# Two LayerNorms and the second layer's routing moved into the attention steps, group by group

### What is the reference?

```python
x = x + 0.5 * ffn(layernorm(x))               # x: 8 x 512 x 128, f32; 4,096 tokens
x = x + attn(layernorm(x))                    # 16 heads of 8; attn ends with a LayerNorm of its own:
                                              #   out = ctx @ wo + bo + x;  (out - mu) * rsqrt(var + eps) * gamma + beta
x = x + 0.5 * ffn(layernorm(x))
# ffn: logits = x @ router_w.T (64 experts); softmax; top 8, renormalised;
#      each expert takes its first 64 tokens (in order): silu(x@wg) * (x@wu) @ wd, weighted, summed per token;
#      plus a shared expert: silu(x@sg) * (x@su) @ ws_down
```

### What was edited?

Both LayerNorms and the residual sum run group by group inside the steps: the first LayerNorm of a group in the step numbered 2 modulo 4, the residual sum and the statistics of the next one in the step after it, its normalisation in the step after that, into z_sb instead of xn_sb. Transposes and logits of groups 0 to 3 stand in the last two steps; the other groups follow. DVE, not ACT, copies the transposes; SP, not ACT, stores the normalised tokens. The loops of SP, GpSimd, DVE and ACT over the steps are written out; TensorE's stays. The maxima go to rows 72 and 73, and both products read 72 and 74 rows where they read 126 and 128, so that the query stacks are no longer filled with zeros; the ring of V is filled with ones once. In the loop over pairs of experts the first copy of sums goes ahead of a match.

```diff
-    MR = P - 2
+    MR = NR                                   # NR = 72
@@ GpSimd
-                for i in range(NBUF):
-                    ins = pool.memset(q_st[i][:, :], 0.0)
...
+                pool.memset(v_all, 1.0).then_inc(s_vini, 1)
...
+                for t in range(3, NT):
+                    n = t - 4
+                    split(t, t % NBUF)
+                    if t + 1 < NT:
+                        center(t + 1, (t + 1) % NBUF)
+                    if n >= 5 and n % GT == 1:
+                        z_rstd((n - 5) // GT)
+                    if n >= 6 and n % GT == 2:
+                        z_gamma((n - 6) // GT)
+                    if n >= 7 and n % GT == 3:
+                        token_rstd(ffns[1], (n - 7) // GT)
@@ DVE
+                def z_var(g):
+                    for t in range(g * GT, (g + 1) * GT):
+                        dve.wait_ge(a_zs, t + 1)
+                        dve.bn_aggr(mvz[:, t, :], statz[:, t, :]).then_inc(a_za, 1)
...
+                def x_add(g):
...
+                    dve.tensor_tensor(xs, xs, z, ALU.add).then_inc(a_fin, 1)
...
+                def xT_copy(g):
...
+                    wait(dve, f.xtp, g + 1)
+                    wait(dve, f.xns[g % 2], 16 * (g // 2 + 1))
+                    dve.tensor_copy(xT_all[:, g * GT * P:(g + 1) * GT * P], bank[g % 2][:]).then_inc(f.xts.sem, 1)
...
+                for n in range(NT):
...
+                        if p == 0 and n >= 6 and n % GT == 2:
+                            z_var((n - 6) // GT)
+                        if p == 1 and n >= 8 and n % GT == 0:
+                            neg_mean(ffns[1], (n - 8) // GT)
...
+                        if p == 3 and n >= 6 and n % GT == 2:
+                            z_neg_mean((n - 6) // GT)
+                        if p == 3 and n >= 7 and n % GT == 3:
+                            x_add((n - 7) // GT)
...
+                        if p in (5, 6) and n >= 7 and n % GT == 3:
+                            x_stats((n - 7) // GT, 2 * (p - 5), 2 * (p - 4))
...
+                        if p == 7 and n >= 7 and n % GT == 3:
+                            x_var((n - 7) // GT)
+                        if n == NT - 2 and p == 1:
+                            xT_copy(0)
...
+                        if n == NT - 1 and p == 1:
+                            xT_copy(2)
+                            scored(1)
+                            routed(0)
...
+                z_var(NG - 1)
+                xT_copy(6)
+                z_neg_mean(NG - 1)
+                routed(5)
+                scored(6)
+                x_add(NG - 1)
+                x_stats(NG - 1, 0, GT)
+                x_var(NG - 1)
+                routed(6)
+                neg_mean(ffns[1], NG - 1)
+                xT_copy(7)
+                scored(7)
+                routed(7)
@@ ACT
+                        if tau in (9, 11, 13, 15) and n >= 6 and n % GT == 2:
+                            z_norm(n - 6 + (tau - 9) // 2)
+                        if tau in (4, 6, 8, 10) and n >= 8 and n % GT == 0:
+                            x_norm(n - 8 + (tau - 4) // 2)
+                        if n == NT - 1 and tau in (6, 14):
+                            route_exps(ffns[1], tau // 8, tau // 8)
@@ TensorE
-                    rows = slice(0, P)
+                    rows = slice(0, MR + 2)
...
+                        if not mid and (n, tau) in ((NT - 2, 10), (NT - 1, 2), (NT - 1, 10)):
+                            g = 2 * (n - (NT - 2)) + tau // 8
+                            transposes(ffns[1], g, g % 2)
+                            logits(ffns[1], g - 1, (g - 1) % 2)
```

More of the change, by code:

```diff
@@ L151, in macaron_kernel @@
         den_r = [carve(GT) for _ in range(2)]
-        lists = carve(2 * NT * E)
+        xT_r = [carve(GT * P) for _ in range(2)]
+        gT = [carve(2 * P) for _ in range(2)]
+        hT = [carve(2 * P) for _ in range(2)]
+        sil = [carve(2 * F) for _ in range(2)]
+        assert used[0] <= 2 * H * P
+        lists = carve(2 * NT * E, 2 * H * P)
         key = lists[:, 0:NT * E // 2].bitcast(BF16)
@@ L396, in ffn @@
                         expert_weights(c)
[L397 to L402, removed]
                 def store_base(g, r):
@@ L504, in step, with store_tokens @@
                         ctx_load(n - 1, (r - 1) % NBUF)
[L505 to L510, removed]
+                def store_tokens(g):
+                    f = ffns[1]
+                    wait(sp, f.xn, g + 1)
+                    sp.dma_start(xw_dram[1].rearrange("(i p) c -> p i c", p=P)[:, g * GT:(g + 1) * GT, 0:D],
+                                 z_sb[:, g * GT * P:(g + 1) * GT * P].rearrange("p (i d) -> p i d", i=GT))\
+                      .then_inc(f.xns[g % 2].sem, 16)
+                for n in range(NT):
                     step(n, n % NBUF)
+                    if n >= 9 and (n - 9) % GT == 0:
+                        store_tokens((n - 9) // GT)
+                store_weights(ffns[1], 0, 0)
                 ctx_store(NT - 1, (NT - 1) % NBUF)
                 ctx_load(NT - 1, (NT - 1) % NBUF)
+                store_tokens(NG - 2)
+                for g in range(1, 5):
+                    store_weights(ffns[1], g, g % 2)
+                store_tokens(NG - 1)
+                for g in range(5, NG):
+                    store_weights(ffns[1], g, g % 2)
             ffn(ffns[0])
@@ L591, in ffn @@
                 pool.wait_ge(s_cst, 4)
[L592 to L599, removed]
+                if f.p == 0:
+                    for g in range(4):
+                        token_rstd(f, g)
+                    for g in range(NG - 1):
+                        if g + 4 < NG:
+                            token_rstd(f, g + 4)
+                        route_weights(f, g, g % 2)
+                    shared_mul(0, 0)
+                    route_weights(f, NG - 1, 1)
+                else:
+                    shared_mul(0, 0)
                 def gather(k):
@@ L694, in attention, with z_rstd, z_gamma @@
             def attention():
[L695 to L709, removed]
+                def z_rstd(g):
+                    tiles = slice(g * GT, (g + 1) * GT)
+                    pool.wait_ge(a_za, GT * (g + 1))
+                    pool.tensor_scalar(rstdz[:, tiles], mvz[:, tiles, 1], LN_EPS, None, ALU.add).then_inc(a_zve, 1)
+                    pool.wait_ge(a_zve, g + 1)
+                    pool.tensor_tensor(rstdz[:, tiles], rstdz[:, tiles], power[:, 0:GT], ALU.pow).then_inc(a_zrs, 1)
+                def z_gamma(g):
                     z = z_sb[:, g * GT * P:(g + 1) * GT * P].rearrange("p (i d) -> p i d", i=GT)
@@ L712, in attention @@
                     pool.tensor_tensor(z, z, gamma_sb[:].unsqueeze(1).to_broadcast([P, GT, P]), ALU.mult).then_inc(a_fin1, 1)
+                split(2, 2)
+                center(3, 3)
+                for t in range(3, NT):
[9 more added lines that the diff above has]
+                        token_rstd(ffns[1], (n - 7) // GT)
+                f = ffns[1]
+                z_rstd(NG - 2)
+                z_gamma(NG - 2)
+                route_weights(f, 0, 0)
+                token_rstd(f, NG - 2)
+                for g in range(1, 4):
+                    route_weights(f, g, g % 2)
+                z_rstd(NG - 1)
+                route_weights(f, 4, 0)
+                z_gamma(NG - 1)
+                token_rstd(f, NG - 1)
+                for g in range(5, NG):
+                    route_weights(f, g, g % 2)
             ffn(ffns[0])
@@ L737, in v_copy @@
                                   b, ALU.add).then_inc(a_read, 1)
-            def ffn(f):
[L740 to L771, removed]
@@ new lines, in neg_mean, with neg_max @@
+            def neg_mean(f, g):
+                tiles = slice(g * GT, (g + 1) * GT)
+                wait(dve, f.rs, g + 1)
+                dve.scalar_tensor_tensor(out=negm[:, tiles], in0=mv[:, tiles, 0], scalar=-1.0, in1=rstd[:, tiles],
+                                         op0=ALU.mult, op1=ALU.mult).then_inc(f.nb.sem, 1)
+            def neg_max(f, g, r):
+                lg = bank[2 + r][:, 0:GT * E].rearrange("p (j e) -> p j e", j=GT)
+                wait(dve, f.lg, g + 1)
+                wait(dve, f.ex, g - 1)
+                dve.tensor_reduce(m_r[r], lg, X, ALU.max, negate=True).then_inc(f.mx.sem, 1)
@@ new lines, in top @@
+            def top(f, g, r):
+                d = d_r[r].rearrange("p (j e) -> p j e", j=GT)
+                e = e_r[r].rearrange("p (j e) -> p j e", j=GT)
+                top = top_r[r].rearrange("p (j e) -> p j e", j=GT)
+                kk = key.rearrange("p (i e) -> p i e", e=E)
+                wait(dve, f.ex, g + 1)
+                for j in range(GT):
+                    dve.max(top[:, j, :], e[:, j, :]).then_inc(f.top.sem, 1)
+                for j in range(GT):
+                    wait(dve, f.top, g * GT + j + 1)
+                    dve.match_replace(d[:, j, :], top[:, j, :], e[:, j, :], 2.0).then_inc(f.rep.sem, 1)
+                wait(dve, f.w, g - 1)
```

(195 more changed lines are left out.)

139 lines of the change are left out of this document (59 added, 80 removed).

### What did one profiled run look like?

One profiled execution on the slowest core, in us unless ns is written; L12 is line 12 of the kernel. 1 busy time (PEld: TensorE's weight loads), 2 busy tenths in 40 slices (PEclk: granted clock), 3 DMA queues, 4 the chain that ended last, 5 costly groups with the idle time before them and its releaser, 6 DMA issues.

```text
span 884.3 us, 17025 instructions
## 1 busy us (share of the span) xinstructions
PE 676.9 (77%) x5060; PEld 313.2 (35%) x5121; DVE 609.2 (69%) x1562; ACT 461.1 (52%) x1060; POOL 400.7 (45%) x519
## 2 busy tenths in 40 slices
PE   4885665804799999999999999999970388567670
PEld 3643444502233333333333333333210264344440
DVE  4898544364878888888888888888713569854430
ACT  5752222201377777777777777777763675222220
POOL 5584778675432232232232232230005658477872
PEclk9996677555799999999999999999995559666765
DMA  6996443343434544544544544444110130544334
GB/s 186 258 230 189 80 69 63 42 107 73 71 68 90 98 84 92 96 80 93 96 80 93 94 81 94 93 80 96 26 47 6 41 85 19 168 74 71 66 41 110
DMA packets 233724, 80.26 MB, mean 91 GB/s; under 512 B 166888, under 2 KB 226440, under 8 KB 233608
## 3 DMA queue, kind: packets, MB, share of 16 engines
q1 hardware_dynamic: 212936, 64.94, 33.3%
q0 software_dynamic: 12288, 10.49, 7.9%
q10 hardware_dynamic: 8448, 4.20, 1.6%
HBM read 49.94 MB, written 31.49 MB: 92 GB/s over the span
## 4 chain that ended last, share of the span: by engine, by line
PE 46%; POOL 16%; issue 14%; DVE 11%; ACT 7%; DMA 4%; POOLq 0%; ACTq 0%; SPq 0%; DVEq 0%
PE psum L1459 14%; PE psum L1450 12%; PE psum L1437 10%; POOL sums L630 7%; ACT arena L1209 5%; POOL arena L605 4%; DMA sums<-sums_sb,sidx 2%; DVE arena L817 2%; PE psum L1255 1%; DVE arena L813 1%; PE psum L1413 1%; DMA arena<-dispatch_rows,arena 1%; ACT xn_sb L1086 1%; PE psum L1399 1%; PE psum L1332 1%
## 5 line engine op out<-in xcount | busy, mean ns | idle before, releaser
L990 DVE TENSOR_REDUCE arena<-psum 128x2 f32<-128x1024 f32 x256 | 308.6, 1220 | 53.0 <-PE psum L1437 50.0
L1209 ACT ACTIVATE arena<-psum 128x512 f32<-128x512 f32 x512 | 282.1, 600 | 115.6 <-PE psum L1450 105.5
L1437 PE MATMUL psum<-arena 126*128 126x512 bf16 x512 | 197.8, 393 | 9.3 <-DVE arena L990 5.1
L1450 PE MATMUL psum<-arena 128*128 128x512 bf16 x451 | 173.1, 387 | 7.1 <-ACT arena L1209 3.3
L1459 PE MATMUL psum<-arena 128*32 128x512 f32 x1024 | 136.2, 604 | 1.3 <-ACT arena L1200 1.3
L686 POOL CAST arena<-arena 128x256 bf16<-128x256 f32 x32 | 12.7, 396 | 264.5 <-issue 260.5
L630 POOL DMA_INDIRECT sums<-sums_sb,sidx x64 | 102.7, 1604 | 44.7 <-issue 20.6
L1450 PEld LDWEIGHTS psum<-arena 128*128 128x128 bf16 x512 | 50.6, 100 | 150.0 <-ACT arena L1209 122.4
L605 POOL DMA_INDIRECT arena<-dispatch_rows,arena x64 | 64.2, 1004 | 30.1 <-issue 18.3
L1322 PE MATMUL psum<-ident,arena 128*128 128x128 f32 x64 | 23.5, 382 | 53.4 <-DMA arena<-dispatch_rows,arena 53.0
L1437 PEld LDWEIGHTS psum<-arena 126*128 126x128 bf16 x512 | 49.5, 99 | 37.7 <-DVE arena L990 15.0
(11 more groups left out here) (139 smaller groups left out, 1132.5 us busy)
## 6 DMA issues: line engine op xcount, KB each, us to landing
arena<-qk_parts SPq DMA_DIRECT2D x128, 96.0 KB
ctx<-arena SPq DMA_DIRECT2D x32, 256.0 KB, 2.0
qk_parts<-arena SPq DMA_DIRECT2D x32, 192.0 KB, 3.8
dispatch_rows<-xn_sb ACTq DMA_DIRECT2D x16, 256.0 KB, 2.3
arena<-lists SPq DMA_DIRECT2D x16, 256.0 KB, 3.3
sums<-x_sb SPq DMA_DIRECT2D x16, 256.0 KB
arena<-qk_parts SPq DMA_DIRECT2D x64, 64.0 KB
arena<-ctx SPq DMA_DIRECT2D x64, 64.0 KB, 2.4
```

What stands on the lines that cost most here:

```text
L990: dve.tensor_reduce(mx_r[r % 2][:, 2 * p:2 * p + 2], src, X, ALU.max).then_inc(a_mx, 1)
L1209: act.activation(p_r[tau % NPB], bank[4 + tau % 2][:, :], ACT.Exp, scale=SCALE).then_inc(a_P, 1)
L1437: ins = pe.matmul(bank[tau % 4][:, :], heads(q_st[r], rows, g)[:, qt * P:(qt + 1) * P], heads(k_st[r], rows, g), start=True, stop=True)
L1450: pe.matmul(bank[4 + tau % 2][:, :], keys, heads(q_st[r], rows, g), start=True, stop=True)\
```

### How fast was the old version?

| | |
|---|---|
| median of 3 runs | 890.56 us (889.44 to 891.1) |
| profiled execution, its own time | 886.09 us |
| its span | 884.3 us |
| PE, DVE, ACT, POOL busy in the span | 676.9, 609.2, 461.1, 400.7 us |
| chain that ended last, by engine | PE 46%, POOL 16%, issue 14%, DVE 11%, ACT 7% |

### What was predicted before the run?

The prediction took the serial LayerNorms, residual and routing, 64 us between last projection and selection, as what the change shortens: 40 us less, 12 us longer attention, net 28, plus 1 us for the zero fill, giving 861 us, range 846 to 876.

### What happened to the run time?

Faster: a run takes 3.9% less time than it did.

The changed kernel takes 854.4 us, median of four runs (852.13 to 861.0), against 890.07 us (889.44 to 891.1) for the kernel before beside it: a ratio of 0.9614, 95% interval 0.9585 to 0.9643. The profiled execution took 853.64 us, its span is 851.9 us.

The account below looks back on a forecast made before the run.

Parts of the forecast that it names:

- The pass of the last group: After the last projection: only one group's LayerNorms and routing must follow, so selection starts 24 us later and not 64, 40 less.
- the estimated rest: Within the last group's pass: 4 us for the two inverse roots, 2 to 4 us for other groups' routing on DVE.
- The longer attention: In the attention steps: inserted normalisations, transposes and logits lengthen attention by 12 us, within 8 to 13.
- the share: In the attention steps: a third of 40 us inserted work (22 on ACT, 18 on DVE) falls outside idle time.
- The queue on DVE: Behind the last projection: other groups' routing queued on DVE takes 2 to 4 us before the selection.
- The zero fill: At the kernel's start: dropping the zero fill of the query stacks saves 1 us, unpriced by any row.
- The strongest way to the other side: In attention: all inserted work lands on the TensorE-ACT-DVE loop, 48 us against 40, kernel takes 899 us; slower 0.05.

### Why was the prediction right, and where it was not?

The prediction was 861 us, range 846 to 876; measured 854.4. The main cause is the one it named: from the last projection of attention to the selection of tokens the kernel needs 24.66 us and needed 64.19. Of the LayerNorms only the last group's two and the second normalisation of the group before it are still done behind the steps, and four groups are transposed, three scored and two routed inside them. With the maxima in rows 72 and 73, no zero fill and the loops written out, and everything else left behind the steps, the kernel took 884.66 us (ratio 0.9960); with the LayerNorms of seven groups in the steps as well 867.0 (0.9762); with that part of the routing there too 854.4 (0.9614). By these ratios, in 888 us, 17.6 us are the LayerNorms with the copies and stores that go along, 13.1 the routing and 3.5 the loops. The terms of the forecast came to 29 us less (40 - 12 + 1); the two profiled spans differ by 32.4 us and the medians by 35.7.

**The pass of the last group.** Predicted 24 us after the last projection, by the rows of the first group's pass; measured 24.66. The size held, and 40 us less was 39.53, but in part by luck: from the second normalisation to the reciprocal it took 10.3 us and not 12, and the estimated rest, the inverse roots and the queue on DVE, 9.4 us and not 6 to 8.

**The longer attention.** Predicted 12 us, as a third of the 40 us of inserted work, with some microseconds for transposes and logits. From the first context copy to the last projection it grew by 4.06 + 5.78 = 9.84 us, but not in the way that was argued. Four terms make it, to 0.1 us, the first three from kernels that differ in one part: the loops written out, not in the sum at all, -3.9 us (steps 13.20 us apart and not 13.36); the LayerNorms in the steps +5.45 us; transposes, logits and exponentials in the last two steps +2.39 us; and +5.78 us between the last context copy and the last projection. The step that failed is the share: the LayerNorms cost a seventh of 40 us, not a third. ACT and DVE had idle time in the stretch from 400 to 650 us (64.7 and 41 of 250 us before), and most of the work fell into it. What it does cost depends on the place: with the second normalisation moved from behind exponentials 4, 6, 8 and 10 to behind 7, 9, 11 and 13 the steps took 3.3 us less in the profile.

**The queue on DVE.** Other groups' routing was expected to stand on DVE behind the last projection, for 2 to 4 us. Most of the wait stood in front: the last tile's division waited on DVE for other groups' top 8, and the projection started 12.45 us behind the last context copy (6.67 before).

**The zero fill.** Dropping it was put at 1 us with no row behind it. GpSimd's first inverse root, the first step of attention on that engine, came 5.85 us earlier (190.80 against 196.64), and yet the first context copy came only 1.87 us earlier (253.60 against 255.47). Of the 5.85 us, 1.75 lie ahead of the first fill, where profiles differ by more than that in kernels that are alike up to there. The other 4.1 are the fills, 2.8 of them the zero fill, by the changed kernel with it put back. What was saved was lost again to TensorE's clock, which the prediction did not look at. With the maxima in rows 72 and 73, and so 72 and 74 rows in the products, the granted clock was half (1.2 of 2.4 GHz) until 243 us; in the kernel before it was full from 230 us for a first time and from 240 us for good. With products of 126 and 128 rows and the fill put back, and the rest of the change kept, the kernel took 852.63 us (ratio 0.9609, interval 0.9580 to 0.9637), and the stretch from the inverse root to the first context copy went from 62.8 back to 58.71 us (58.83 before). With the new rows and without the zero fill, but nothing else of the change, the kernel took 888.35 against 888.16 us. So the new rows and the saved fills cancel, 4.0 against 4.1 us in the profiles, and the gain has nothing to do with them.

**The strongest way to the other side.** If all inserted work had fallen on the loop of TensorE, ACT and DVE, the kernel would have taken 899 us. The steps that hold it were 13.20 to 13.90 us apart, on the average 13.43 (context copies 6 to 26, 332.87 to 601.54 us), where 13.20 is a step without any.

What stays open: why the routing taken out of the last steps cost 13 us in the timed runs and 9.5 in its stretches of the profile. In that profile the first context copy came 4.7 us later, ahead of it at half clock, and how much of that the other runs of that kernel had isn't known. Open is also why products with fewer rows stood longer at half clock; the runs show only that they did.

### What carries over to other kernels?

A stage that runs over all tiles behind a loop can go into the loop by groups, and its end then costs the pass of one group: price that pass from the first group's rows (here 24 us, measured 24.66), and the inserted work by the idle time of the engines that take it, far below its sum (5.45 of 40 us here). Try its place within the step, too: the same normalisations three exponentials later shortened the steps by 3.3 us in the profile. Look at what stands ahead of the longest chain on an engine: the last projection started 5.8 us later, behind other groups' top 8 on DVE. Whether that top 8 behind the division would have saved time isn't shown, as DVE has to do it either way.

### What did the runs show of the hardware?

Products of 72 rows take the time of products of 126: 400 against 393 ns each over all 512, and 389 with 74 rows against 387 with 128 (of these 451 are in the trace), by the pages' groups. These lines are from the page of the kernel before, and then of the changed one.

```profile
L1437 PE MATMUL psum<-arena 126*128 126x512 bf16 x512 | 197.8, 393 | 9.3 <-DVE arena L990 5.1
L1450 PE MATMUL psum<-arena 128*128 128x512 bf16 x451 | 173.1, 387 | 7.1 <-ACT arena L1209 3.3
```

```profile
L1564 PE MATMUL psum<-arena 72*128 72x512 bf16 x512 | 201.5, 400 | 4.0 <-DVE arena L1011 3.2
L1577 PE MATMUL psum<-arena 74*128 74x512 bf16 x512 | 197.8, 389 | 4.0 <-ACT arena L1331 2.1
```

The Trainium skill says the same of fewer rows in "TensorE: Matmul & The Clock Gate", section "Why this matters for your kernels": a single product over 32 rows takes as long as one over 128. Here the trace agrees.

The clock did not come up alike with them. With 72 and 74 rows TensorE was busy for 3.7 to 4.0 of every 4 us from 230 to 242 us, and the granted clock stayed at half (1.2 GHz) through all of it. In six profiles with these rows it went to full (2.4 GHz) 50 to 63 us behind GpSimd's first inverse root, and the stretch from there to the first context copy took 61.7 to 67.5 us; in two with 126 and 128 rows it was first full after 33 and 34 us, and the stretch took 58.7 and 58.8. The 32 us behind the inverse root are alike: 135 TensorE instructions, the engine busy for 17.44 and 17.45 us, all at half clock. One of the two kernels with 126 and 128 rows is the changed one with its rows and the fill put back, and with the fill put back alone the stretch was 61.9 us, so the rows are what the difference goes with. Once at full clock, the kernel with 72 and 74 rows stayed there through the steps (1.00 from 246 to 640 us).

A loop written out in place of one with registers, on SP, GpSimd, DVE and ACT, made each full step 0.16 us shorter (13.20 against 13.36), although TensorE kept its own loop.
